# A graph attention layer: q projected late into rows of q, x and first edge, gathered once, and one-hot columns made by VectorE alone

**Trace summary.** The page is one execution under the profiler, slowest core; times in us unless marked ns, Lnnn a source line. Parts: engine busy times, 40 slices in busy tenths (PEclk is TensorE's granted clock), DMA queues, the critical chain, the costliest instruction groups (busy, mean ns, idle before and its releaser), DMA issues. The chain is left out here.

```text
span 3649.2 us, 81094 instructions
## 1 busy us (share of the span) xinstructions
PE 2404.8 (66%) x8615; PEld 1288.1 (35%) x8615; DVE 2997.1 (82%) x9476; ACT 2290.9 (63%) x9987; POOL 2359.5 (65%) x2269
## 2 busy tenths in 40 slices
PE   2887786630005777777777777777777777777787
PEld 2776543320002333333333333333333333333354
DVE  8877887982116998898899899899999999987687
ACT  0111022210006888888888888888898888987766
POOL 3334200757677777777777777777777777777455
PEclk9998897765558999999999999999999999998799
DMA  1221172576316888888888888888888888888844
GB/s 37 71 70 60 50 129 87 151 255 182 103 16 191 242 244 240 238 247 238 239 244 244 238 248 244 236 249 246 244 250 244 249 247 249 251 237 210 161 145 136
DMA packets 384358, 699.01 MB, mean 192 GB/s; under 512 B 67526, under 2 KB 253030, under 8 KB 384152
## 3 DMA queue, kind: packets, MB, share of 16 engines
q0 software_dynamic: 153088, 492.76, 48.3%
q1 hardware_dynamic: 218506, 204.47, 17.8%
q10 hardware_dynamic: 12702, 1.10, 0.8%
HBM read 619.59 MB, written 78.70 MB: 191 GB/s over the span
## 5 line engine op out<-in xcount | busy, mean ns | idle before, releaser
L945 POOL DMA_INDIRECT kv<-kv_rows,idx x1698 | 1793.2, 1056 | 551.2 <-issue 377.6
L997 ACT ACTIVATE pv<-kv,s 128x33 f32<-128x33 f32 x6792 | 1621.9, 310 | 56.5 <-ACT s L991 35.6
L1059 PE MATMUL sum_ps<-pv,ident 128*128 128x264 f32 x1698 | 620.7, 448 | 660.5 <-DVE pv L847 659.5
L807 DVE TENSOR_TENSOR prod<-kv,q 128x512 f32<-128x512 f32 x849 | 587.1, 691 | 172.8 <-DMA kv<-kv_rows,idx 162.6
L1063 PE MATMUL sum_ps<-pv,ident 128*128 128x264 f32 x1698 | 594.7, 433 | 72.8 <-DVE pv L855 64.2
L1061 PE MATMUL sum_ps<-pv,ident 128*128 128x264 f32 x1698 | 608.1, 440 | 37.8 <-ACT pv L997 19.3
L1059 PEld LDWEIGHTS sum_ps<-pv,ident 128*128 128x128 f32 x1698 | 258.9, 192 | 1020.6 <-DVE pv L847 1020.6
L814 DVE TENSOR_REDUCE s<-prod 128x16 f32<-128x512 f32 x849 | 576.3, 679 | 8.5 <-issue 0.3
L1063 PEld LDWEIGHTS sum_ps<-pv,ident 128*128 128x128 f32 x1698 | 273.0, 193 | 322.6 <-DVE pv L855 306.2
L1061 PEld LDWEIGHTS sum_ps<-pv,ident 128*128 128x128 f32 x1698 | 265.9, 192 | 342.4 <-ACT pv L997 333.7
L847 DVE TENSOR_TENSOR pv<-kv,s 128x264 f32<-128x264 f32 x849 | 367.0, 432 | 1.9
(11 more groups left out here) (167 smaller groups left out, 2765.1 us busy)
## 6 DMA issues: line engine op xcount, KB each, us to landing
q<-q_perm SPq DMA_DIRECT2D x849, 128.0 KB
kv<-kv_rows,idx POOLq DMA_INDIRECT x1698
kv_rows<-kv_st SPq DMA_DIRECT2D x98, 260.0 KB, 3.7
xt_sb<-in_xT SPq DMA_DIRECT2D x98, 128.0 KB, 3.3
node_rows<-q_st SPq DMA_DIRECT2D x98, 128.0 KB, 3.6
x_perm<-hots SPq DMA_DIRECT2D x1, 12544.0 KB, 40.1
q_perm<-kv_st SPq DMA_DIRECT2D x98, 128.0 KB, 1.9
x<-x_perm SPq DMA_DIRECT2D x98, 128.0 KB, 2.0
```

Of the source, the lines that this page charges most:

```text
L807: dve.tensor_tensor(prod[:, :, :], kv[:, j, :, 0:D], q[:, j, :].unsqueeze(1).to_broadcast([P, G, D]), ALU.mult).then_inc(prod_made, 1)
L945: pool.indirect_dma_start(out=kv[:, j, g, :], out_offset=None, in_=kv_rows, in_offset=bass.IndirectOffsetOnAxis(ap=idx[:, j, g:g + 1], axi ...
L997: last = act.activation(pv[:, b, V * VW + at_h:V * VW + at_h + HD + 1], kv[:, j, V, D + at_h:D + at_h + HD + 1], ACT.Copy, scale=s[:, b, V ...
L1059: pe.matmul(sum_ps[b][:, 0:VW], ident[:, :], pv[:, b, g * VW:(g + 1) * VW], start=g == 0, stop=False)
```

**Old kernel.**

| | before |
|---|---|
| time, median of 3 | 3647.47 us |
| the profiled execution's own time | 3651.06 us |
| its span | 3649.2 us |
| VectorE busy | 2997.1 us (82%) |
| TensorE busy | 2404.8 us (66%) |
| GpSimd busy | 2359.5 us (65%) |
| ScalarE busy | 2290.9 us (63%) |
| DMA, mean over the span | 192 GB/s |

**Computes.**

```python
q = (x @ Wq.T + bq).reshape(N, HEAD_DIM, HEADS) * HEAD_DIM ** -0.5
k = (x @ Wk.T + bk).reshape(N, HEAD_DIM, HEADS)
v = (x @ Wv.T + bv).reshape(N, HEAD_DIM, HEADS)
s = einsum('edh,edh->eh', q[src], k[dst])
m = segment_max(s, src, N)
e = exp(s - m[src])
z = segment_sum(e, src, N)
out = segment_sum((e / z[src])[:, None, :] * v[dst], src, N)
x = layernorm(x + out.reshape(N, -1) @ Wo.T + bo)
```

**Change tried.** Q is no longer projected with k and v. The k,v tiles come first: four bodies ahead of each chunk's count but the first, and the last eight bodies with the two odd tiles once the degrees are known. Then q tiles are projected from a second load of x: four bodies at once, one behind each of the first eight turns of the node order, four behind phases 13 to 15, and all that are left behind the last transpose. Each q tile is stored as rows [q, x, first edge]. GpSimd gathers such rows once, in groups of 14 tiles, and each group is stored to `qx_perm` as [q, x]. VectorE makes all one-hot columns, a chunk after every 15 sorting stages; the last chunk is counted in eight parts. The first six phases sort 1600 columns rather than 2048.

The core of the diff:

```diff
-QW = D + 1
+QW = 2 * D + 1
+QXS = 520
+QG = 14
+QSLOTS = 4
+QR = 8
...
-POOL_HOTS = 28
...
-        HOT_AT = {1: 0, 5: 1, 7: 2, 8: 3, 9: 4}
-        ORDER_AT = 10
-
-
+        HOT_AT = {0: 0, 15: 1, 30: 2, 45: 3, 60: 4}
+        ORDER_AT = 71
+
+
+        SHORT = 6
         BODIES = TILES // R
-        EARLY, MIDDLE = [3, 3, 2, 2, 0], 4
-        AFTER_TURN = {1: 1, 3: 1, 5: 1, 9: 1}
-        AFTER_PHASE = {13: 1, 14: 1, 15: 2, 16: 2}
-        assert sum(EARLY) + MIDDLE + sum(AFTER_TURN.values()) + sum(AFTER_PHASE.values()) == BODIES
+        EARLY, MIDDLE, Q_MIDDLE = [0, 4, 4, 4, 4], 8, 4
+        PARTS = [(a, a + CH // 8) for a in range(0, CH, CH // 8)]
+        FIRST_PARTS = 4
+        Q_TURNS = {which: 1 for which in range(0, 8)}
+        Q_PHASES = {12: 0, 13: 1, 14: 1, 15: 2}
+        assert sum(EARLY) + MIDDLE == BODIES
...
+                stages = [0.0]
+
                 def stage(bufs, c, lo, width, bit):
 
+                    if stages[0] in HOT_AT:
+                        hot_chunk(HOT_AT[stages[0]])
+                    if stages[0] >= ORDER_AT and not begun[0]:
+                        begun[0] = True
+                    stages[0] += width / SF if width in (SF, HALF) else 1
...
-                    for v in range(POOL_HOTS, TILES):
+                    for v in range(TILES):
                         last = dve.tensor_scalar(hot_hi[:, :, v, :], words(hi_b, c), float(v), None, ALU.is_equal)
...
                 for k in range(1, FBITS + 1):
-                    if k in HOT_AT:
-                        hot_chunk(HOT_AT[k])
-                    if k == ORDER_AT:
-                        begun[0] = True
+                    if k == SHORT + 1:
+                        settle()
+                        did(dve.memset(A[c][:, EF:].bitcast(I32), SENTINEL))
+                        for a in range(0, SF, 1 << k):
+                            if a >= EF and a >> k & 1:
+                                flip(A[c][:, a:a + (1 << k)])
                     for bit in range(k - 1, -1, -1):
-                        c = stage(A, c, 0, SF, bit)
+                        c = stage(A, c, 0, EF if k <= SHORT else SF, bit)
...
-            done = sum(EARLY) + MIDDLE
-            for value, what, which in sorted(turns + quarters, key=lambda ask: ask[0]):
+            done = 0
+            parts = list(PARTS[FIRST_PARTS:])
+            counted = [(at["row_sum"], "after_count", None)]
+            for value, what, which in sorted(turns + quarters + counted, key=lambda ask: ask[0]):
                 work.append((what, which))
-                more = AFTER_TURN.get(which, 0) if what == "nodes" else AFTER_PHASE.get(which[0], 0) if which[1:] == ("back", 3) else 0
+                if parts:
+                    assert what == "quarter"
+                    if which[2] % 2:
+                        work.append(("part", parts.pop(0)))
+                    continue
+                if what == "after_count":
+                    done = Q_MIDDLE
+                    continue
+                more = Q_TURNS.get(which, 0) if what == "nodes" else Q_PHASES.get(which[0], 0) if which[1:] == ("back", 3) else 0
+                more = min(more, BODIES - done)
                 if more:
                     work.append(("bodies", (done, done + more)))
                     done += more
-                    if done == BODIES:
-                        work.append(("tiles", range(BODIES * R, TILES)))
+            work.append(("bodies", (done, BODIES)))
+            work.append(("tiles", range(BODIES * R, TILES)))
...
+                def store_row(t, j, turn):
+                    sp.wait_ge(xr_in[j], 16 * turn + 16)
+                    sp.wait_ge(q_staged, t + 1)
+                    sp.dma_start(node_rows[bass.ds(t * P, P), :], q_st[:, j, 0:QW]).then_inc(q_out[j], 16)
+
+                sp.wait_ge(kv_made, TILES)
+                for j in range(R):
+                    load_again(j, (TILES + j) % R, 0)
+                sp.wait_ge(hot_used, CHUNKS)
+                for t in range(R):
+                    load_row(t, t)
+
+                def q_step(t, j, turn, lap, first=False):
+
+                    sp.wait_ge(q_made, t + 1)
+                    load_again(t + R, (TILES + j) % R, 0)
+                    if not first:
+                        sp.wait_ge(q_out[(j + R) % QR], 16 * turn)
+                    load_row(t + R, (j + R) % QR)
+                    store_row(t, j % QR, lap)
...
+                for g in range(TILES // QG):
+                    sp.wait_ge(qx_in[g], 16 * QG)
+                    sp.dma_start(qx_perm[g * QG * P:(g + 1) * QG * P, :].rearrange("(t p) d -> p t d", p=P),
+                                 qx[:, g % QSLOTS, :, 0:2 * D]).then_inc(qx_out[g % QSLOTS], 16)
+                for j in range(QSLOTS):
+                    sp.wait_ge(qx_out[j], 16 * len(range(j, TILES // QG, QSLOTS)))
...
-                for c in range(CHUNKS):
-                    if c:
-                        pool.wait_ge(hot_used, c)
-                    for v in range(POOL_HOTS):
-                        last = pool.tensor_scalar(hot_hi[:, :, v, :], words(hi_b, c), float(v), None, ALU.is_equal)
-                    last.then_inc(pool_hots_made, 1)
...
                 pool.wait_ge(nodes_ready, 1)
+                for j in range(QR):
+                    pool.wait_ge(q_out[j], 16 * len(range(j, TILES, QR)))
+
+                def take_starts(g):
+
+                    pool.wait_ge(qx_in[g], 16 * QG)
+                    pool.tensor_copy(start_f[:, g * QG:(g + 1) * QG].unsqueeze(2),
+                                     qx[:, g % QSLOTS, :, 2 * D:QW]).then_inc(start_taken, 1)
+
                 for t in range(TILES):
-                    pool.indirect_dma_start(out=x_all[:, t, :], out_offset=None, in_=x_rows,
+                    g, i = t // QG, t % QG
+                    if i == QG // 2 and g:
+                        take_starts(g - 1)
+                    if i == 0 and g >= QSLOTS:
+                        pool.wait_ge(qx_out[g % QSLOTS], 16 * (g // QSLOTS))
+                        pool.wait_ge(start_taken, g - QSLOTS + 1)
+                    pool.indirect_dma_start(out=qx[:, g % QSLOTS, i, 0:QW], out_offset=None, in_=node_rows,
                                             in_offset=bass.IndirectOffsetOnAxis(ap=node_id[:, t:t + 1], axis=0),
-                                            bounds_check=NP - 1, oob_is_err=False).then_inc(x_got, 16)
-                for j in range(R):
-                    pool.wait_ge(q_out[j], 16 * len(range(j, TILES, R)))
-                    pool.wait_ge(kv_out[j], 16 * len(range(j, TILES, R)))
-                pool.wait_ge(starts_out, 16)
-
-                def take_starts(u):
-
-                    most = min(R, TILES - u)
-                    for t in range(u, u + most):
-                        pool.wait_ge(qg_in[t % QR], 16 * (t // QR) + 16)
-                    pool.tensor_copy(start_f[:, u:u + most].unsqueeze(2), qg[:, u % QR:u % QR + most, D:QW].bitcast(I32)).then_inc(start_taken, 1)
-
-                for t in range(TILES):
-                    if t >= QR:
-                        pool.wait_ge(qg_out[t % QR], 16 * (t // QR))
-                        pool.wait_ge(start_taken, (t - QR) // R + 1)
-                    pool.indirect_dma_start(out=qg[:, t % QR, 0:QW], out_offset=None, in_=node_rows,
-                                            in_offset=bass.IndirectOffsetOnAxis(ap=node_id[:, t:t + 1], axis=0),
-                                            bounds_check=NP - 1, oob_is_err=False).then_inc(qg_in[t % QR], 16)
-                    if t >= QR - 1 and t % R == R - 1:
-                        take_starts(t - QR + 1)
-                for u in range(TILES // R * R - R, TILES, R):
-                    take_starts(u)
+                                            bounds_check=NP - 1, oob_is_err=False).then_inc(qx_in[g], 16)
+                take_starts(TILES // QG - 1)
...
                 for c in range(CHUNKS):
-                    count_chunk(c)
+                    if c:
+                        bodies(kv_tile, done, done + EARLY[c])
+                        done += EARLY[c]
+                    if c < CHUNKS - 1:
+                        count_chunk(c)
                     if c == 0:
                         pe.wait_ge(w_in, 16)
                         pe.wait_ge(sort_done, at["bias"])
-                    project_bodies(done, done + EARLY[c])
-                    done += EARLY[c]
-
-                pe.wait_ge(sort_done, at["row_sum"])
-                pe.matmul(misc_ps[:, 256:257], upper[:, :], row_sum[:, :], start=True, stop=True)
-                pe.matmul(misc_ps[0:1, 128:256], row_max[:, :], ident[:, :], start=True, stop=True).then_inc(offs_made, 1)
-                project_bodies(done, done + MIDDLE)
+                for a, b in PARTS[0:FIRST_PARTS]:
+                    count_chunk(CHUNKS - 1, a, b)
+
+                def after_count():
+                    pe.wait_ge(sort_done, at["row_sum"])
```

(154 more changed lines are left out.)

41 lines of the change are left out of this document (15 added, 26 removed).

**Predicted.** GpSimd's gather, not the edge sort, was taken to bound prepare: starting at about 885 us and ending near 1050, it puts clearing near 1057 against 967. The sum is +90 us: 3738 us, range 3685 to 3775.

**After the run.** Change in run time: +3.4%.

The changed kernel takes 3772.3 us, the median of four runs (3757.25 to 3776.38), against 3648.16 us before, now the median of four runs too (3641.82 to 3651.3). The ratio is 1.0335, with a 95% interval from 1.0303 to 1.0367: 124 us slower. Its profiled execution has a span of 3774.6 us.

What follows compares the result with a forecast made beforehand.

Steps and rivals of the forecast that it cites:

- VectorE's gain: One-hot columns in prepare: all 1130 at 0.153 us each on VectorE, 173 us against 219 us, 46 us less.
- The stall behind the count: Phase 12 of the sort: VectorE stalls some 70 us while TensorE projects 34 k,v and 16 q tiles, 85 us.
- The end of the sort: In prepare: sort ends at about 860 us, near the 848 of before; last transposes at 830 us.
- The serial tail: Behind the last transpose: 34 q tiles take 40 to 65 us; gather waits for their stores, about 885 us.
- The single gather: End of prepare: gather and stores move 51 MB at 313 GB/s, about 165 us, ending near 1050 us.
- What followed was taken as unchanged: Behind the clearing: the rounds and the finish keep their time.

**Why the prediction was right in its direction, and where it was off.**

Forecast were 3738 us with a range of 3685 to 3775; measured were 3772.3 us, at the very end of the range. That the number fell inside the range is in good part luck: the largest single cause isn't in the prediction, and without it the kernel would have been level with the one before, below the range.

**The main cause of the measured outcome** is the store of the new rows. They are 2052 bytes long and lie end to end, so that they start at multiples of 4 bytes. With rows of 2080 bytes and nothing else altered, the kernel took 3652.2 us and not 3772.3, level with the kernel before (ratio 1.0015, 0.9991 to 1.0039). With rows 2080 bytes apart but stores still 2052 bytes long it took 3662.6 us, so it is the place of the rows that counts and not their length. In the tail of q tiles, the packets of all transfers take 69 us of engine time for each stored tile, with padded rows 25 us, and the store lands in 13.2 us and not in 3.5. I had read the bytes of this store and not its addresses; the prediction names no such cost. What in the memory path makes it dear stays open: the long packets are mostly the loads of x between these stores (a mean of 356 ns, 50 with padded rows), and the kernel before stores 1024-byte rows 1028 bytes apart, which also start at multiples of 4 bytes, and they land in 3.6 us.

**VectorE's gain: right.** The claim was that all columns would cost 0.153 us each, 173 us and not 219. They took 172.8 us. The kernel before with only this part of the change took 3594.8 us, ratio 0.9871. The Trainium skill, in "SBUF — State Buffer", section "Terms", describes a pair of ports for which VectorE and GpSimd arbitrate, with the loser fully blocked. The trace agrees as far as it goes: the same operation fell from 0.259 to 0.153 us when GpSimd stopped working beside it; no run here tells a full block from a slower share.

**The stall behind the count: right in kind, 24 us too small.** I expected VectorE to stall some 70 us behind 34 k,v tiles and 16 q tiles of 85 us together. It stalled 93.6 us. The k,v tiles took the 68 us that they should. The q tiles took 44 us and not 17. With padded rows they took 32 us and the stall was 80.6 us, so the slow stores are 12 us of this; the rest is that TensorE waits for x at these tiles in any case, the first time 3.7 us, and runs below its full clock (0.80 granted between 475 and 515 us with padded rows).

**The end of the sort: the number right by chance.** About 860 us were forecast, 868.5 us measured, and the last transposes at 838.7 us and not 830. But the gains and the stall that the prediction names add up to less: 848 us, less 46 and 10, less the 51 of the 59.7 us of waits that did go, plus the stall of 70 are about 811 us. With padded rows the sort does end at 813.5 us. The difference from there to 868.5 us is again the slow stores, which lengthened the stall and the waits for turned node tables.

**The serial tail: right in kind, mis-sized.** This is the step that missed by most. I gave 34 q tiles behind the last transpose 40 to 65 us, and so q ready at about 885 us. It took from 838.7 us to the start of the gather at 961.4 us, 123 us. At 2.0 us a tile, as with padded rows, it takes from 783.7 to 855.9 us, 72 us, still over the estimate. That the tail is serial at all was confirmed: with the last q tiles moved beside the sort the changed kernel took 3684.7 us, 88 us less, and with rows padded as well 3574.7 us, 1.9% faster than before the change.

**The single gather: mis-sized the other way.** I took 313 GB/s, by one store of 1 KB rows, as the limit for the gather and its stores, and made 165 us of it. That reading was too low: this store didn't run alone, and between 780 and 810 us of the kernel before it and the first gathers of q moved 361 GB/s together. Larger packets did better still: a 1024-byte packet took 46 ns there (median), a 2048-byte packet of the new stores 84 ns. The single gather and its stores ran at 394 GB/s and its 98 issues took 128 us, from 961.4 to 1089.8 us. The 98 issues of the gather of x before the change took 132 us for half the bytes, so the issues are the likely limit. From the start of the gather to the clearing it was 148 us and not the 172 of the forecast. This error of 24 us hid part of the other, 76 us at the start of the gather: by the terms alone, prepare was to end 90 us later and ended 142 us later.

**What followed was taken as unchanged**, and it ran 17 us shorter in the profiled execution (2667 us from the clearing on by the first engine, 2684 before), nearly all of it in VectorE's wait for gathered k,v rows, 140.2 us against 162.6. The kernel before with VectorE's columns alone, whose rounds are the same code, has 2669 us and 152.9 us. The changed kernel with padded rows and the tail beside the sort has 2643 us and 126.7 us. So two kernels with the same rounds differ by 15 us, and two others by 24 us, and what makes this stays open.

The balance: the one-hot part alone brings 51 us, and the accumulator is cleared at 919 us and not at 967. Replacing two gathers (642.9 to about 957 us) by one of 128 us looks like far more, but the gather can now start only when all of q is projected and stored. In the kernel as changed that is 961 us; with padded rows it is 856 us, and the clearing starts at 1003 us; with the tail beside the sort as well it is 787 us, and the clearing starts at 937 us. That is 30 us earlier than before the change, but 18 us later than with the one-hot part alone. This last kernel is still 20 us faster than the one with the one-hot part alone (3574.7 and 3594.8 us), and by the profiled executions the difference lies in the rounds and the finish, 2643 against 2669 us; whether reading q and x from one tensor has a part in it wasn't tested. So no run shows that the single gather shortens prepare.

**What to carry to other kernels.**

Look at where the rows of a DRAM scratch tensor start, not only at how long they are: one added column made 2052-byte rows end to end, and that alone cost 120 us; seven spare columns gave it back. When DMA engines show as full while the bytes per second are low, compare the mean engine time of packets with that of packets of the same size elsewhere, for every kind of transfer in the queue, before calling it a bandwidth limit. Work put off to a later place must still be done before its consumer, so find the first instruction that waits for all of it: tiles left behind the last transpose delayed a gather of 98 tiles by their full length. And hold a combined change against its best part alone: here that part ended prepare earlier than the whole did, in every form that was run.

**What the runs showed of the hardware.**

Stores of 2052-byte rows from on-chip memory to rows 2052 bytes apart ran, with the loads beside them, at 150 GB/s with the DMA engines full; with rows 2080 bytes apart, starting at multiples of 32 bytes, the same mix moved 255 GB/s with the engines 0.77 busy. From the two tails, the whole mix takes (69 - 25) / 128 = 0.34 us of engine time more for each row stored; this is an estimate, and most of it is booked on the packets of the loads. The Trainium skill, in "DMA: Bandwidth & Descriptors", section "How a descriptor splits into AXI transactions", says that a descriptor whose start is not 256-byte aligned pays for bytes before its start that are fetched and not used. Rows 2080 bytes apart mostly miss those boundaries too, and 2052-byte stores to them landed in 3.7 us where they landed in 13.2 us at 2052 bytes apart. So this rule doesn't tell the two apart; the measurement decides here. No run tells whether the step lies at 8, 16 or 32 bytes. It isn't the start alone either: stores of 1024-byte rows 1028 bytes apart landed in 3.6 us in the kernel before.

A gather by GpSimd of 2 KB rows and stores of 2 KB rows, both at once, moved 394 GB/s (1.02 of the DMA engines by the profile). Before the change, between 780 and 810 us, a store of 1 KB rows and a few gathers beside it moved 361 GB/s at 1.05. The medians of single packets agree: 46 ns for 1024 bytes, 84 ns for 2048.
